# A bound in a register on the loop's indirect gathers of an embedding table

### Which function is being tuned?

```python
behaviors = x[:, :-1]
mask = (behaviors > 0).astype(jnp.float32)[..., None]
query = emb[x[:, -1]]
ub = emb[behaviors] * mask
q = jnp.broadcast_to(query[:, None, :], ub.shape)
feat = jnp.concatenate([q, ub, q - ub, q * ub], axis=-1)
h = dice(feat @ au_W1 + au_b1, au_a1)
h = dice(h @ au_W2 + au_b2, au_a2)
score = h @ au_W3 + au_b3
interest = (ub * score * mask).sum(axis=1)
comb = jnp.concatenate([interest, query], axis=-1)
m = jax.nn.relu(comb @ mlp_W1 + mlp_b1)
m = jax.nn.relu(m @ mlp_W2 + mlp_b2)
out = jax.nn.sigmoid((m @ mlp_W3 + mlp_b3)[:, 0])
```

### What was edited?

Each gather of the loop is issued with a bound, the number of the last row of the table, and with the setting that an index beyond it is skipped without an error. The ids are clamped to the table before, as they were, so that no index lies beyond the bound. The 128 gathers of the query rows ahead of the loop stay as they were.

```diff
                     for t in range(POOL_TILES[par]):
                         pool.indirect_dma_start(rows[:, par, t, :], None, masked_emb,
-                                                bass.IndirectOffsetOnAxis(ids_ok[:, par, t:t + 1], 0)
+                                                bass.IndirectOffsetOnAxis(ids_ok[:, par, t:t + 1], 0),
+                                                bounds_check=V - 1, oob_is_err=False
                                                 ).then_inc(gathered[par][t // CHUNK_TILES], 16)
```

### Where does the old version spend its time?

How to read it: one execution, slowest core, us unless ns; L and a number is a source line. 1 busy time by engine, 2 the same in 40 slices (tenths; PEclk the granted TensorE clock), 3 DMA queues, 4 the chain that set the end, 5 groups by cost and what they waited for, 6 DMA issues and landing times.

```text
span 30860.9 us, 457454 instructions
## 1 busy us (share of the span) xinstructions
PE 15960.9 (52%) x46672; PEld 7338.0 (24%) x46672; DVE 13776.2 (45%) x26058; ACT 1571.0 (5%) x1368; POOL 23238.0 (75%) x24632
## 2 busy tenths in 40 slices
PE   3555555555555555555555555555555555555555
PEld 1222222222222222222222222222222222222222
DVE  3444444444444444444444444444444444444444
ACT  0000000000000000000000000000000000000000
POOL 7777777777777777777777777777777777777776
PEclk7666666666666666666666666666666666666666
DMA  3222222222222222222222222222222222222221
GB/s 64 29 29 29 29 29 29 29 29 29 29 29 29 29 29 29 29 29 29 29 29 29 29 29 29 29 29 29 29 29 29 29 29 29 29 29 29 29 29 25
DMA packets 1107077, 911.92 MB, mean 30 GB/s; under 512 B 682467, under 2 KB 709236, under 8 KB 1103572
## 3 DMA queue, kind: packets, MB, share of 16 engines
q0 software_dynamic: 788096, 808.59, 14.8%
q10 hardware_dynamic: 141618, 44.21, 3.2%
q1 hardware_dynamic: 174258, 33.60, 3.2%
HBM read 883.56 MB, written 26.29 MB: 29 GB/s over the span
## 4 chain that ended last, share of the span: by engine, by line
POOL 75%; issue 25%; PE 0%; POOLq 0%; DVE 0%; ACT 0%; DMA 0%; DVEq 0%
POOL rows L326 75%; POOL interest L315 0%; PE stat_ps L472 0%; PE z_ps L465 0%; POOLq L320 0%; PE turned L338 0%; POOLq L324 0%; PE score_ps L449 0%; PE score_ps L444 0%; PE z_ps L383 0%; PE z_ps L478 0%; PE z_ps L385 0%; POOLq L322 0%; PE score_ps L371 0%; DVE gate L733 0%
## 5 line engine op out<-in xcount | busy, mean ns | idle before, releaser
L326 POOL DMA_INDIRECT rows<-masked_emb,ids_ok x24500 | 23116.5, 944 | 7479.6 <-issue 7479.6
L673 DVE COPY featT<-turned 128x512 f32<-128x512 f32 x3200 | 2208.3, 690 | 9859.3 <-PE turned L338 9637.6
L383 PE MATMUL z_ps<-featT,w_row 128*64 128x512 f32 x6400 | 4398.2, 796 | 4252.2 <-DVE featT L673 4252.2
L338 PE MATMUL turned<-ident,rows 128*128 128x128 f32 x12800 | 2692.9, 351 | 5603.4 <-DMA rows<-masked_emb,ids_ok 5069.8
L385 PE MATMUL z_ps<-prodT,wparts 128*64 128x512 f32 x6400 | 4012.2, 729 | 0.0
L338 PEld LDWEIGHTS turned<-ident,rows 128*128 128x128 f32 x12800 | 1831.7, 179 | 8590.6 <-DMA rows<-masked_emb,ids_ok 6335.8
L428 PE MATMUL z_ps<-hidden,w_plain 128*64 128x512 f32 x3200 | 2054.3, 974 | 1839.0 <-DVE hidden L745 1839.0
L774 DVE TENSOR_TENSOR z_ps<-rows,score_ps 128x512 f32<-128x512 f32 x3200 | 2206.6, 695 | 103.3
L674 DVE TENSOR_TENSOR prodT<-turned,queryT 128x512 f32<-128x512 f32 x3200 | 2174.6, 680 | 0.0
L762 DVE TENSOR_TENSOR interest<-interest,z_ps 128x512 f32<-128x512 f32 x3200 | 2157.0, 679 | 0.0
L430 PE MATMUL z_ps<-gate,w_gated 128*64 128x512 f32 x3200 | 1779.0, 866 | 480.2 <-DVE gate L733 480.2
(11 more groups left out here) (66 smaller groups left out, 5819.3 us busy)
## 6 DMA issues: line engine op xcount, KB each, us to landing
rows<-masked_emb SPq DMA_DIRECT2D x70400, 0.2 KB
rows<-masked_emb ACTq DMA_DIRECT2D x70400, 0.2 KB
rows<-masked_emb,ids_ok POOLq DMA_INDIRECT x24500, 3.4
masked_emb<-emb ACTq DMA_DIRECT2D x1, 25000.0 KB
ids_raw<-ids SPq DMA_DIRECT2D x202, 64.0 KB
sp_ids<-byte_ids SPq DMA_DIRECT2D x201, 1.5 KB
act_ids<-byte_ids ACTq DMA_DIRECT2D x200, 1.5 KB
interest<-emb,query_ids POOLq DMA_INDIRECT x128
```

What stands on the lines that cost most here:

```text
L326: pool.indirect_dma_start(rows[:, par, t, :], None, masked_emb, bass.IndirectOffsetOnAxis(ids_ok[:, par, t:t + 1], 0)).then_inc(gathered[p ...
L338: last = pe.transpose(turned[:, c % 2, r * P:(r + 1) * P], src[:, 2 * r:2 * r + 2, :].rearrange("p t d -> p (t d)"), ident[:, :])
L383: pe.matmul(z, w_row[:, :], featT[:, c % RING, :], start=True, stop=False)
L673: dve.tensor_copy(featT[:, c % RING, :], turned[:, c % 2, :]).then_inc(chunk_copied, 1)
```

### How fast was the old version?

| | |
|---|---|
| time, median of 3 runs | 30917.79 us (30917.55 to 30917.89) |
| profiled execution, its own time | 30862.83 us |
| span of that execution | 30860.9 us |
| POOL (GpSimd) busy | 23238.0 us, 75% |
| PE (TensorE matmul) busy | 15960.9 us, 52% |
| DVE (VectorE) busy | 13776.2 us, 45% |
| ACT (ScalarE) busy | 1571.0 us, 5% |
| GpSimd's gathers in the loop | 24500 |
| moved by DMA over the span | 911.92 MB, 30 GB/s |

### What was expected?

The prediction took GpSimd's serial issue of 24500 gathers to bound the kernel. With the register write hidden and no work removed, 47 ns more per gather added 1150 us to 30920 us: 32070 us, range 30850 to 33900.

### What happened to the run time?

Run time went up by 4.2%.

The kernel became slower: 32209.76 us median (32209.46 to 32211.32, 4 runs) against 30917.84 us before, a ratio of 1.0418 with a 95% interval of 1.0405 to 1.0431, or 1292 us. Divided by 24500 gathers that is 52.7 ns each.

What follows compares the result with a forecast made beforehand.

Steps and rivals of the forecast that it cites:

- GpSimd's chain bounds the kernel: Loop's gathers, line 326: issued one behind another at 1.25 us pitch, 24500 make 30596 us of the 30861 us span.
- The register write is hidden: Before the loop's gathers: writing the bound to a register, perhaps every time, adds no time; short instructions run ahead of the engine.
- The size of the test: In each loop gather: comparing 128 indices with the bound takes a twentieth of 944 ns, 47 ns, so 1150 us in all.
- a test of whole vectors of indices: Alternative form of the comparison in each gather: perhaps 10 ns a gather, giving 31160 us.
- a branch at each index: Alternative form of the comparison in each gather: up to 120 ns a gather, giving 33860 us.
- The rival that the time would stay: Gather's descriptor routine already compares against a default bound, so time stays at 30920 us; chance of same 0.25.

### Why the time came out as predicted, and why one reason was wrong

**The cause.** With the bound, GpSimd is occupied about 53 ns longer by each gather, and the loop's 24500 gathers follow one another on the path that ends last. The traces show 944 ns before and 999 ns after, with the idle time between gathers the same (7479.6 and 7479.1 us in all). The 128 gathers of the query rows, left without a bound, are a control: their median duration is 944 ns in the trace before and 947 ns in the one after, so some 3 of the 55 ns seem not to be the bound's. The other 52 ns, 24500 times, are 1274 us, and the median grew by 1292 us (30917.84 to 32209.76 us). In another program, in which only every other step carried the bound, the bounded gathers of 64 rows took 938 ns and the others 900.

**GpSimd's chain bounds the kernel, so a gather's change counts 24500 times: right.** The span grew by 1346.7 us in the traces and the gathers' busy time by 1348.8. TensorE, VectorE and ScalarE waited longer. TensorE's busy time grew as well, from 15960.9 to 16306.2 us, but the chain that ended last gives it 0% in either trace.

**The register write is hidden: right, and shown.** The prediction expected the bound to be written to a register before every gather, at no cost. The compiled kernel does write it ahead of every gather, 29 ns each, 24500 times; put end to end that would be 710 us. But in the chain of waits the write falls in the 0.30 us that lies between two gathers in any case. With the register written once ahead of the loop the kernel had one instruction more than before instead of 24500, and still took 1.0416 times the time (interval 1.0399 to 1.0434), against 1.0418 with the writes, each against the kernel before on its own chip. The trace had offered the ground for this: at 200 step boundaries GpSimd's queue has waits and an increment, and no idle time before a gather was above 0.3 us. After the change the last register write starts at 32094.0 us and the last gather at 32109.9 us, 15.9 us or about 12 gathers later (at 1.30 us each): the queue had run that far ahead of the work.

**The size of the test: about right (47 ns estimated, 53 measured), by a wrong step.** The prediction divided 944 ns by 128 indices, took the 7.4 ns for work on each index, and put the test at a twentieth of it. That step failed: the duration does not go by index. In one program with smaller gathers, a gather of 32 rows without the bound took 865 ns and one of 64 rows 900 ns; 128 rows take 944. So the rows cost under 1 ns each, (944 - 865) / 96; carried on to no rows at all, that leaves an estimated 840 ns that don't depend on the size. The price of the bound has the same shape: 39 ns at 32 rows, 38 at 64, 43 at 96, 52 at 128. Had it gone by index it would have been 13 ns at 32 rows. That a twentieth of the gather's duration came near the 53 ns was luck. Two other prices that the prediction named, 10 ns for a test of whole vectors of indices and 120 ns for a branch at each index, were given without any row to work them out from.

That fits what the Trainium skill says in "DMA: Bandwidth & Descriptors", section "Anatomy of one DMA — SWDGE (gpsimd) path", of descriptor generation: many descriptors can be emitted before the incremental cost shows. The runs agree: 96 more rows added 79 ns to 865 ns.

**The rival that the time would stay: it fell.** It had the gather make this comparison already, against a default bound, so that the time would have stayed at 30918 us; it rose to 32209.76 us. Whether a gather without a bound makes some comparison isn't shown: the runs show only that the bounded form costs more.

**Readiness to skip rows doesn't set the price alone.** With an index beyond the bound set to be an error, the kernel took 32474.05 us (one run, 30861.7 before on that chip), 1009 ns a gather: more than the skipping form, not less.

What stays open is what GpSimd does in those 53 ns: comparing, reading the register, or taking another path through its program. The traces show one span for each gather and nothing inside it. No index was beyond the bound in any run, so what a skipped row costs or saves wasn't tried either.

### What carries over to other kernels?

Where a chain of indirect gathers on GpSimd sets the time, this option is paid on every one. Here the bound cost 4.2%, which a kernel whose ids are clamped beforehand can save, and moving the bound to a register written once gives nothing back. Before dividing an instruction's duration by its elements, ask whether it is fixed: here a gather of a quarter of the rows took 92% of the time (865 of 944 ns), so fewer and larger gathers should matter more than cheaper indices, though no run tried larger ones. And a chain that shows a new queue entry (2% for POOLq here) has not necessarily grown by it: compare the idle time between the instructions before and after.

### What was not expected of the hardware?

- A gather of 32 rows of 256 bytes occupies GpSimd for 865 ns, one of 128 rows for 944 ns.
- Both bounded forms cost, and the one in which an index beyond the bound is an error costs most (one run): 944 ns without a bound, 996 with skipping, 1009 with the error.
- The register write ahead of each gather, 29 ns, cost nothing that the times show: 1.0418 times the time of before with 24500 writes in the loop, 1.0416 with one write ahead of it.
- The duration of a gather is not the transfer: 0.94 us on GpSimd, 3.4 us from issue to landing. The Trainium skill has this in "Perfetto Trace Analysis", section "DMA Instruction — SWDGE (GPSIMD)": the profiled end of such an instruction is when the last descriptor has been made, not when the data has moved. The trace agrees in that the rows land after the span's end; with the bound the landing went from 3.4 to 3.5 us, while the engine's share went from 944 to 999 ns.
